# Scatters ordered only at the edges of an expert, four row buffers, and attention waits moved to their first readers

**Trace summary.** How to read it: one execution, slowest core, us unless ns; L and a number is a source line. 1 busy time by engine, 2 the same in 40 slices (tenths; PEclk the granted TensorE clock), 3 DMA queues, 4 the chain that set the end, 5 groups by cost and what they waited for, 6 DMA issues and landing times. The chain is left out here.

```text
span 1747.2 us, 23350 instructions
## 1 busy us (share of the span) xinstructions
PE 1470.3 (84%) x7010; PEld 1136.1 (65%) x7019; DVE 1038.2 (59%) x2139; ACT 772.2 (44%) x1483; POOL 568.2 (33%) x583
## 2 busy tenths in 40 slices
PE   1457787788999999999969999999999962799994
PEld 1235555566778777877857777877877841676663
DVE  6887876644556565566566565656665666832221
ACT  1435444454445454544544454544544435433331
POOL 1134433423332333233212333233333200454442
PEclk9769898989999999999979999999999986899997
DMA  4201000010000000001002000000010065255553
GB/s 169 97 25 37 25 12 0 1 58 30 19 30 12 18 30 12 30 18 57 12 1 79 20 28 17 25 18 30 12 30 0 1 227 206 54 92 90 91 87 58
DMA packets 56302, 81.07 MB, mean 46 GB/s; under 512 B 3441, under 2 KB 32625, under 8 KB 56257
## 3 DMA queue, kind: packets, MB, share of 16 engines
q1 hardware_dynamic: 47520, 60.07, 10.1%
q0 software_dynamic: 8736, 20.45, 6.7%
HBM read 61.90 MB, written 18.61 MB: 46 GB/s over the span
## 5 line engine op out<-in xcount | busy, mean ns | idle before, releaser
L657 POOL TENSOR_SCALAR probs<-probs,row_sum_inv 128x512 f32<-128x512 f32 x256 | 176.0, 694 | 482.8 <-DVE row_sum_inv L1375 482.8
L937 ACT ACTIVATE probsT_hi<-ps 128x512 fp32r<-128x512 f32 x256 | 150.7, 589 | 261.7 <-PE ps L1847 261.7
L1356 DVE CUSTOM_DVE_ANT_0 masked_scores<-ps,penalty 128x512 f32<-128x512 f32 x256 | 174.8, 683 | 48.5 <-PE ps L1688 30.9
L910 ACT ACTIVATE probs<-masked_scores,neg_max 128x512 f32<-128x512 f32 x256 | 184.6, 721 | 30.2 <-DVE neg_max L1356 29.8
L1387 DVE TENSOR_TENSOR probsT_lo<-ps,probsT_hi 128x512 fp32r<-128x512 f32 x256 | 176.5, 690 | 33.0 <-ACT probsT_hi L937 29.8
L1847 PE MATMUL ps<-ident,probs 128*128 128x128 f32 x1024 | 154.5, 274 | 1.6 <-DVE probsT_lo L1387 1.0
L1847 PEld LDWEIGHTS ps<-ident,probs 128*128 128x128 f32 x1024 | 128.4, 142 | 35.5 <-DVE probsT_lo L1387 1.2
L1403 DVE TENSOR_TENSOR oT_lo<-ps,oT_hi 128x512 fp32r<-128x512 f32 x64 | 44.3, 692 | 153.2 <-ACT oT_hi L949 153.2
L1417 DVE SCALAR_TENSOR_TENSOR x_tok<-ps,y_gate,x_tok 128x512 f32<-128x512 f32 x128 | 96.1, 751 | 63.9 <-PE ps L1688 62.1
L1686 PE MATMUL ps<-kT_hi,qT_hi 128*128 128x512 f32 x256 | 111.9, 437 | 23.3 <-POOL wq_lo L568 16.4
L1686 PE MATMUL ps<-probsT_hi,v_hi 128*128 128x512 f32 x256 | 111.6, 436 | 4.6 <-DVE probsT_lo L1387 3.7
(11 more groups left out here) (316 smaller groups left out, 3405.6 us busy)
## 6 DMA issues: line engine op xcount, KB each, us to landing
wq_raw<-in_L_xattn_Wq SPq DMA_DIRECT2D x16, 512.0 KB, 3.3
wo_raw<-in_L_xattn_Wo SPq DMA_DIRECT2D x16, 512.0 KB, 3.4
x_tok<-in_x SPq DMA_DIRECT2D x4, 1024.0 KB, 6.5
gate_up<-in_fside_BxS2xS SPq DMA_DIRECT2D x4, 1024.0 KB, 5.3
out_y<-x_tok SPq DMA_DIRECT2D x4, 1024.0 KB, 8.9
expert_raw<-in_L_ffn_gate_w SPq DMA_DIRECT2D x8, 512.0 KB, 8.3
expert_raw<-in_L_ffn_up_w SPq DMA_DIRECT2D x8, 512.0 KB, 8.8
expert_raw<-in_L_ffn_down_w SPq DMA_DIRECT2D x8, 512.0 KB, 9.1
```

Of the source, the lines that this page charges most:

```text
L657: ins = G.tensor_scalar(pr[h][:, i, :], pr[h][:, i, :], rinv[h][:, i:i + 1], 1.0, ALU.mult, ALU.mult)
L910: A.activation(pr[h][:, i, :], sm[i][:, :], ACT.Exp, bias=nbias[h][:, i:i + 1], scale=-1.0, accum_out=rsum[h][:, i:i + 1]).then_inc(s_exp[ ...
L937: A.activation(pTh[:, i, :], ps[:, 2 + i % 2, :], ACT.Copy).then_inc(s_pth, 1)
L1356: V.tensor_tensor_reduce(out=sm[i][:, :], in0=ps[:, i % 2, :], in1=pen[:, bl, :], scale=-SCALE, scalar=3.0e38, op0=ALU.add, op1=ALU.min, a ...
```

**Old kernel.**

| what | value |
|---|---|
| time, median of 3 runs | 1742.75 us (1739.22 to 1744.75) |
| the profiled execution: its own time, and its span | 1748.97 us, 1747.2 us |
| TensorE (PE) busy | 1470.3 us, 84% |
| VectorE (DVE), ScalarE (ACT), GpSimd (POOL) busy | 1038.2, 772.2, 568.2 us |
| chain that ended last, the largest share | DMA out_y<-expert_rows,row_token 10% |
| gathers and scatters on GpSimd | 39 and 39 |
| first and last write of a row buffer (L1022) | 1514.3 us, 1734.6 us |

**Reference program.**

```python
x = x + tanh(g_xattn[0]) * smooth_quant_expert(layernorm(x), fside, ctx)     # stage A
x = x + tanh(g_ffn[0])   * ternary_ffn(layernorm(x), w_fc, w_proj)           # stage B
# stage C: attention, 16 heads of 128, 8 key and value heads, text 512 x context 512, 4 batches
q = layernorm(x) @ Wq;  k = ctx @ Wk;  v = ctx @ Wv
x = x + tanh(g_xattn[1]) * (softmax(mask(q k^T / sqrt(128))) v) @ Wo
# stage D: 8 experts, top 2 of 8 for each of 2048 tokens
flat = layernorm(x)
topw, topi = top_k(softmax((norm_w * rms_norm(flat)) @ router_w.T), 2)       # topw normalized
expert_out[e] = (silu(flat @ gate_w[e]) * (flat @ up_w[e])) @ down_w[e]
x = x + tanh(g_ffn[1]) * 4 * sum over the two chosen e of topw * expert_out[e]
```

**Patch.** Three things are done.

1. The scatter of tile t always waits for the scatter of tile t - 2, and for that of tile t - 1 only where t is the first or the last tile of its expert, or an idle tile. VectorE computes for each tile the semaphore value to wait for, with six small operations more in the plan, and GpSimd reads it into a register ahead of each scatter.
2. ScalarE writes the rows of the tiles into four buffers in turn (before: two), so it waits for the scatter of tile t - 4 and not of tile t - 2.
3. In attention GpSimd splits the query weights first and signals them by a semaphore of their own. TensorE waits for them right before the first query product of the next group; before, it waited for all of the group's weights ahead of the scores. The wait for normalized probabilities stands behind the first scores, and the product of the probabilities with v waits for their high part for two of its matmuls, and for the low part ahead of the third.

```diff
+NY = 4
-    yrow = [buf(pd, f"expert_rows{i}", [P, D], FP32) for i in range(2)]
+    yrow = [buf(pd, f"expert_rows{i}", [P, D], FP32) for i in range(NY)]
...
         def scatter(t):
             i = t % 2
+            if t == 3:
+                pool.wait_ge(s_order, 1)
+            if t >= 3:
+                after = pool.value_load(order[0:1, t:t + 1], min_val=16, max_val=16 * NTILE)
             wait_alone(pool, s_yrow, LEAD + t + 1, s_passed)
-            if t:
+            if t >= 2:
+                wait_alone(pool, s_sc[i], 16 * (t // 2), s_passed)
+            if t >= 3:
+                wait_alone(pool, s_sc[1 - i], after, s_passed)
+            elif t:
                 wait_alone(pool, s_sc[1 - i], 16 * ((t + 1) // 2), s_passed)
-            G.indirect_dma_start(out_rows, ..., yrow[i][:, :], None,
+            G.indirect_dma_start(out_rows, ..., yrow[t % NY][:, :], None,
                                  bounds_check=B * S - 1, compute_op=ALU.add).then_inc(s_sc[i], 16)
...
         def rows_out(t0, pair=0):
-            if t0 >= 2:
-                act.wait_ge(s_sc[t0 % 2], 16 * (pair + t0 // 2))
-            A.activation(yrow[t0 % 2][:, :], ps[:, 6 + t0 % 2, :], ...)
+            if t0 >= NY:
+                act.wait_ge(s_sc[t0 % 2], 16 * (pair + t0 // 2 - NY // 2 + 1))
+            A.activation(yrow[t0 % NY][:, :], ps[:, 6 + t0 % 2, :], ...)
...
# the plan, on VectorE
+        V.tensor_tensor(tstep[:, :], texf[:, 1:], texf[:, 0:NTILE], ALU.subtract)
+        ch.link(V.tensor_scalar(tslot[:, :], texf[:, 0:NTILE], -1.0, NE - 1.0, ALU.mult, ALU.add))
+        V.tensor_scalar(slot_of[:, :], tslot[:, :], 0.0, None, ALU.max)
+        ch.link(V.tensor_tensor(tedge[:, 1:], tstep[:, 1:], tstep[:, 0:NTILE - 1], ALU.max))
+        ch.link(V.scalar_tensor_tensor(tedge[:, 1:], texf[:, 1:NTILE], NE - 0.5, tedge[:, 1:], ALU.is_ge, ALU.max))
+        V.scalar_tensor_tensor(order[:, 1:], tedge[:, 1:], 16.0, tbase[...], ALU.mult, ALU.add).then_inc(s_order, 1)
...
# attention, on GpSimd: group()
             if last is not None:
+                split_q(grp + 1)
                 split_k(grp + 1)
                 split_v(grp + 1)
-                split_q(grp + 1)
...
# attention, on TensorE
         def attend_part(n, i, h, bl):
+            pe.wait_ge(s_pth, n * TT + i + 1)
+            T.matmul(ps[:, 5, :], vh[bl][:, i, :], pTh[:, i, :], start=(i == 0), stop=False)
+            T.matmul(ps[:, 5, :], vl[bl][:, i, :], pTh[:, i, :], start=False, stop=False)
             pe.wait_ge(s_ptl[i % 2], LEAD + n * 2 + i // 2 + 1)
-            mm = three(ps[:, 5, :], vh[bl][:, i, :], vl[bl][:, i, :], pTh[:, i, :], pTl[:, i, :],
-                       i == 0, i == TT - 1)
+            mm = T.matmul(ps[:, 5, :], vh[bl][:, i, :], pTl[:, i, :], start=False, stop=(i == TT - 1))
...
         def group(grp, n0, m0, last, following=None):
-                pe.wait_ge(s_pn, n + 1)
-                if u == 2 and more_q:
-                    pe.wait_ge(s_w1, LEAD + grp + 2)
                 for i in range(TT):
                     if more_s:
                         scores(n + 1, i, 1 - h, nbl)
+                    if i == 0:
+                        pe.wait_ge(s_pn, n + 1)
                     turn(n, i, h)
+                    if u == 2 and more_q and i == 0:
+                        pe.wait_ge(s_wq, grp + 2)
                     if h == 0 and more_q:
                         query_part(n + 2, i, h, 1 - bl)
```

More of the change, by code:

```diff
@@ L248, in flamingo_gated_kernel @@
     colj = buf(pr_, "column_token_tile", [P, NCOL], FP32)
-    texp = buf(pr_, "tile_compare", [1, NTILE, NE], FP32)
-    texf = buf(pr_, "tile_expert_f", [1, NTILE], FP32)
+    texp = buf(pr_, "tile_compare", [1, NTILE + 1, NE], FP32)
+    texf = buf(pr_, "tile_expert_f", [1, NTILE + 1], FP32)
+    tslot = buf(pr_, "tile_slot_f", [1, NTILE], FP32)
+    tstep = buf(pr_, "tile_expert_step", [1, NTILE], FP32)
+    tedge = buf(pr_, "tile_edge", [1, NTILE], FP32)
+    tbase = buf(pr_, "tile_wait_base", [1, (NTILE - 1) // 2, 2], FP32)
     real = buf(pr_, "tile_real", [P, NTILE], FP32)
@@ L285, in flamingo_gated_kernel @@
     slot_of = buf(pd, "tile_slot", [1, NTILE], I32)
+    order = buf(pd, "scatter_order", [1, NTILE], I32)
     wrow = buf(pd, "row_weight", [P, NTILE], FP32)
@@ L370, in flamingo_gated_kernel @@
     s_w2raw = sem("c_out_weights_in")
-    s_w1 = sem("c_qkv_weights_split")
+    s_wq = sem("c_q_weights_split")
+    s_w1 = sem("c_kv_weights_split")
     s_w2 = sem("c_out_weights_split")
@@ L423, in flamingo_gated_kernel @@
     s_plan = sem("d_plan")
+    s_order = sem("d_scatter_order")
     s_wrow = sem("d_row_weights")
@@ L570, in split, with split_q, split_k @@
                 ins.then_inc(last, 1)
-        def split_k(grp):
+        def split_q(grp):
             wait_alone(pool, s_w1raw, 48 * grp + 48, s_passed)
             wait_alone(pool, s_q, LEAD + grp * 4, s_passed)
-            split(grp, 0, wkh, wkl, wk_raw)
+            split(grp, 0, wqh, wql, wq_raw, s_wq)
+        def split_k(grp):
+            split(grp, 1, wkh, wkl, wk_raw)
         def split_v(grp):
-            split(grp, 1, wvh, wvl, wv_raw)
-        def split_q(grp):
-            split(grp, 2, wqh, wql, wq_raw, s_w1)
+            split(grp, 2, wvh, wvl, wv_raw, s_w1)
         def split_out(grp):
@@ L631, in iteration @@
             if first_c:
-                split_k(0)
+                split_q(0)
             if main:
@@ L636, in iteration @@
             if first_c:
-                split_v(0)
+                split_k(0)
             slot(7)
             if first_c:
-                split_q(0)
+                split_v(0)
             if main:
@@ L688, in _ @@
         G.iota(iota_j[:, :, :], pattern=[[0, 2], [1, B * TT]], base=0, channel_multiplier=0, **small)
+        G.iota(tbase[:, :, :], pattern=[[16, (NTILE - 1) // 2], [0, 2]], base=0, channel_multiplier=0, **small)
         G.memset(onesb[:, :], 1.0)
@@ L728, in scatter @@
             i = t % 2
+            if t == 3:
+                pool.wait_ge(s_order, 1)
+            if t >= 3:
+                after = pool.value_load(order[0:1, t:t + 1], min_val=16, max_val=16 * NTILE)
             wait_alone(pool, s_yrow, LEAD + t + 1, s_passed)
-            if t:
+            if t >= 2:
[3 more added lines that the diff above has]
+            elif t:
                 wait_alone(pool, s_sc[1 - i], 16 * ((t + 1) // 2), s_passed)
-            G.indirect_dma_start(out_rows, bass.IndirectOffsetOnAxis(ap=row_tok[:, t:t + 1], axis=0), yrow[i][:, :], None,
+            G.indirect_dma_start(out_rows, bass.IndirectOffsetOnAxis(ap=row_tok[:, t:t + 1], axis=0), yrow[t % NY][:, :], None,
                                  bounds_check=B * S - 1, compute_op=ALU.add).then_inc(s_sc[i], 16)
@@ L1019, in rows_out @@
                 act.wait_ge(s_wrow, 1)
-            if t0 >= 2:
-                act.wait_ge(s_sc[t0 % 2], 16 * (pair + t0 // 2))
-            A.activation(yrow[t0 % 2][:, :], ps[:, 6 + t0 % 2, :], ACT.Copy, scale=wrow[:, bass.ds(t, 1)]).then_inc(s_yrow, 1)
+            if t0 >= NY:
+                act.wait_ge(s_sc[t0 % 2], 16 * (pair + t0 // 2 - NY // 2 + 1))
+            A.activation(yrow[t0 % NY][:, :], ps[:, 6 + t0 % 2, :], ACT.Copy, scale=wrow[:, bass.ds(t, 1)]).then_inc(s_yrow, 1)
         act.wait_ge(s_plan, 1)
@@ L1046, in _ @@
                 expert_hi(7)
[L1047 to L1051, removed]
+        loops = (NTILE - 2 - FLAT) // NY
+        with act.Fori(0, loops) as turn:
+            for i in range(NY):
+                slot(FLAT + i, turn * (NY // 2))
+        for t in range(FLAT + NY * loops, NTILE + 1):
             if t + 1 < NTILE:
@@ L1540, in _ @@
                         ALU.mult).then_inc(s_hot, 1)
-        ch.link(V.tensor_tensor(texp[:, :, :], tiles_to[0:1, None, :].broadcast_to([1, NTILE, NE]),
-                                iota_l[0:1, 0:NTILE, None].broadcast_to([1, NTILE, NE]), ALU.is_lt))
+        ch.link(V.tensor_tensor(texp[:, :, :], tiles_to[0:1, None, :].broadcast_to([1, NTILE + 1, NE]),
+                                iota_l[0:1, 0:NTILE + 1, None].broadcast_to([1, NTILE + 1, NE]), ALU.is_lt))
         V.tensor_scalar(real[:, :], iota_l[:, 0:NTILE], tiles_to[:, NE - 1:NE], None, ALU.is_le)
@@ L1545, in _ @@
         ch.link(V.tensor_reduce(texf[:, :], texp[:, :, :], AX.X, ALU.add))
-        ch.link(V.tensor_scalar(texf[:, :], texf[:, :], -1.0, NE - 1.0, ALU.mult, ALU.add))
-        V.tensor_scalar(slot_of[:, :], texf[:, :], 0.0, None, ALU.max)
+        V.tensor_tensor(tstep[:, :], texf[:, 1:], texf[:, 0:NTILE], ALU.subtract)
[3 more added lines that the diff above has]
+        ch.link(V.scalar_tensor_tensor(tedge[:, 1:], texf[:, 1:NTILE], NE - 0.5, tedge[:, 1:], ALU.is_ge, ALU.max))
+        V.scalar_tensor_tensor(order[:, 1:], tedge[:, 1:], 16.0, tbase[:, :, :].rearrange("p a b -> p (a b)"),
+                               ALU.mult, ALU.add).then_inc(s_order, 1)
         dve.wait_ge(s_inverted, 1)
@@ L1919, in _ @@
```

(2 more changed lines are left out.)

**Outcome.** New time over old: 0.9667, so faster.

The changed kernel takes 1685.57 us (1684.66 to 1686.6), against 1743.75 us (1739.22 to 1748.09) for the kernel before beside it: a ratio of 0.9667, with a 95% interval of 0.9649 to 0.9685, or 58 us off. One run of the kernel before, beside the last two experiments, took 2659.39 us at a granted clock of 0.741 and is left out of every comparison.

The account below looks back on a forecast made before the run. With scatters ordered only at edges, TensorE was to bound the loop, as it does attention. Loop 17, tail 5, query weights 15, high part 2, less 2 for costs: 37 us off 1742.75, about 1706 us, range 1693 to 1724 us.

Parts of the forecast that it names:

- The rate of the loop: Expert loop: TensorE becomes the limit, 5.2 us a tile allowed; 0.55 us on some 31 tiles gives 17 us.
- where nothing held TensorE yet: Expert loop, kernel before: a stretch with 71 matmuls in 15 us, taken as 5.07 us a tile of 24 matmuls.
- The allowance up to 5.2 us for edges and late gathers: Expert loop: TensorE's time per tile, 5.07 us, raised to 5.2 us.
- about half of the scatters would still be in order: Expert loop: about half still wait for their predecessor at 5.8 us; others follow as GpSimd issues them, near 4 us.
- The row buffers: Expert loop: they make ScalarE, then TensorE, wait for the scatter chain; four absorb the unevenness of the scatters.
- The tail: End of the loop: stays serial at about 5.5 us a step, but starts when TensorE is through; about 5 us gained.
- The query weights: Attention: waits for their low part cost TensorE 16.4 us in 14 waits; splitting them first gains 15 us.
- The low part of the probabilities: Attention: starting earlier on the probabilities' high part gives up to 3.7 us; 2 us taken.
- up to 3.7 us: Attention: the most that the earlier start on the high part of the probabilities was said to give.
- Costs: Plan and expert loop: the extra plan operations and register reads take back 1 to 2 us.
- The strongest way to the other side: Expert loop: GpSimd needs 6.4 us a tile instead of 5.77 and sets the pace; about 1750 us; chance of slower 0.03.

Follow-up runs that it names:

- the last two experiments: The changed kernel with two row buffers in place of four, 1684.89 us, and the changed kernel itself again, 1685.88 us, beside the kernel before at 1748.96 us.

**Why the prediction was right in direction and too small.**

**The main cause.** The kernel became 58 us faster (ratio 0.9667) because TensorE, which limits both stages, no longer stops at three waits: for the chain of ordered scatters in the expert loop (about 32 us), for the query weights in attention (about 19 us), and for the low part of the probabilities in attention (about 14 us). In the loop it is the order between scatters that counts, and not the number of buffers. Each of the three was measured alone: with the loop's part only the kernel took 1715.09 us, with the query weights' part only 1727.46 us, and with the high part first only 1732.5 us, beside 1746.84 us for the kernel before. Their ratios multiply to 0.9635; the whole change gave 0.9667 in one comparison and 0.9644 in another.

**The prediction named the three waits and got their sizes wrong.** It summed 17 + 5 + 15 + 2 - 2 = 37 us. The traces have 29.4 + 3.9 + 20.1 + 12.8 us and no cost to be seen. The steps that failed are two terms of that sum above all: the rate of the loop (17 us, 12 too few), and the late low part of the probabilities (2 us, 11 too few).

- *The rate of the loop: 17 us predicted, 29.4 us measured.* That order between scatters set the pace was right: with four buffers and every scatter still ordered the kernel took 1714.01 us, and its scatters were 5.7 to 5.9 us apart. The failed step was to take a stretch at the loop's start, "where nothing held TensorE yet", for TensorE's own rate: 71 matmuls in 15 us, 5.07 us a tile. In the changed kernel the first two stretches of 15 us have 68 and 71, and a later one has 76; a tile takes 4.87 us there (row writes of tiles 20 to 30: 1583.5 to 1632.2 us). At the loop's start VectorE was busy for 13.87 of 15 us, and the fourth row write (1529.91 us) already waited for a scatter, so this was no free rate. The first row writes of the kernel before show it, 4.85 and 4.92 us apart:

```profile
1514.31 0.69 ACT L1022 ACTIVATE expert_rows<-ps,row_weight 128x512 f32<-128x512 f32 x1 [0.81 <-PE ps L2023]
1519.16 0.69 ACT L1022 ACTIVATE expert_rows<-ps,row_weight 128x512 f32<-128x512 f32 x1 [0.47 <-PE ps L2023]
1524.08 0.69 ACT L1022 ACTIVATE expert_rows<-ps,row_weight 128x512 f32<-128x512 f32 x1 [0.80 <-PE ps L2023]
1529.91 0.69 ACT L1022 ACTIVATE expert_rows<-ps,row_weight 128x512 f32<-128x512 f32 x1 [1.54 <-DMA out_y<-expert_rows,row_token]
```

A tile's 18 matmuls of 512 columns at their undisturbed 0.233 us and its 6 transposes at 0.109 us make 4.85 us, which is the better floor. The allowance up to 5.2 us for edges and late gathers was not needed either. That about half of the scatters would still be in order was right (20 of the 38 behind the first start only after the one before them has landed); the others were put near 4 us with no row for it, and GpSimd issues them 3.3 us apart where nothing else holds them. The tiles 0 to 35 went from 5.78 to 4.94 us each, 0.84 us on 35 tiles, where the prediction had 0.55 us on 31.
- *The row buffers: said to pass the chain on, and to be needed to absorb the unevenness.* The first half was incomplete. ScalarE did wait for scatters, 116.8 us in 36 times, but with four buffers and full order it waited 0.8 us once and the loop was as slow as before: GpSimd's one program of gathers and scatters passes the chain on as well. The second half was wrong. With two buffers and order at the edges only, the kernel took 1684.89 us, and with four 1685.88 us on the same chip. In the trace with two buffers a tile's scatter starts 5.4 to 7.9 us ahead of the next write of its buffer (tiles 5 to 34) and has landed 0.4 to 3.1 us before it, so two buffers had room enough once the chain was gone.
- *The tail: 5 us predicted, 3.9 us measured.* The last row write now stands 16.6 us before the end, in place of 12.6 us, because the idle tiles at the end are in order as before and TensorE runs ahead of them; the last scatters are 5.4 to 6.1 us apart. That the tail would start sooner was right: the scatter of tile 35 now starts 2.4 us behind its row write, before 6.8 us.
- *The query weights: 15 us predicted, 20.1 us measured.* The step was the size taken from the list of waits, 16.4 us of idle time, less something for a stall that moves on. None moved on. Before, the starts of the two matmuls around each of the 14 waits were 1.55 to 1.57 us apart in place of 0.23 us, so each cost 1.33 us and not the 1.17 us shown as idle, and the next matmul came 0.1 us late as well: 20.0 us in all.
- *The low part of the probabilities: 2 us predicted, 12.8 us measured.* The step "up to 3.7 us" took the idle time of the matmul row for the cost. In one such wait the row shows 0.15 us or none, and the matmuls after it start 0.41 us late in all. Ahead of the matmuls with the high part, 35 of 159 starts were late by more than 0.07 us before the change; 3 are now. By their starts the 35 cost 10.3 us, and the matmul behind each was 0.11 us late as well, 3.9 us more; the 3 that are left cost 1 us, which makes a gain of 13.2 us beside the 12.8 us measured. Idle time hidden in this way was the largest relative miss of the sum.
- *Costs: 1 to 2 us predicted, none found.* The stretch from the last transpose to the first gather, with the plan's six extra operations in it, is 1.2 us shorter. The load into a register takes 0.28 us or more of GpSimd's sequencer (median 0.29 us), and a scatter still starts 0.3 us behind the gather ahead of it.
- *The strongest way to the other side*, GpSimd at 6.4 us a tile and a time of 1750 us, did not come: a gather and a scatter take GpSimd 3.3 us where nothing holds it, against 4.87 us of TensorE.

Against the 66.2 us of the four gains stand 3.3 us that unchanged code ahead of attention took longer in this trace; with attention's 33.2 us in place of its two parts, and 1.1 us from the stretches around the plan, the spans are 64.3 us apart.

The start of the tiles' matmuls at the loop's head, where two row writes are 6.2 and 5.7 us apart in the changed kernel, was not taken apart by a run. The trace shows how the first of them may come about, though no run tests it: GpSimd's issue of a gather at 1489.83 us took 3.98 us in place of 1.06 us, beside a split of expert weights on VectorE that ran from 1489.52 to 1492.87 us; the gather landed 6.4 us after its start, and TensorE waited for it at 1496.24 us. Scatters with no order at all were not tried, since tiles of two experts may add to the same row.

**What to carry to other kernels.**

When a semaphore keeps accumulating transfers in order, ask which pairs can really touch the same rows: here it is kept for the first and last tiles of 8 experts and the idle tiles, out of 39, and taking the order of the rest away gave 32 us, where more buffers alone under full order gave nothing that could be seen. The Trainium skill, "DMA: Bandwidth & Descriptors", section "Rules for kernel authors", states that an accumulating transfer reads its destination and writes it later, so that another write in between is lost; no run here shows such a loss, and the order at edges is kept for it.

The cost of a wait on TensorE is the distance between the starts of the matmuls around it, less the undisturbed distance; in this kernel with the next matmul's delay a long wait cost 1.43 us and showed 1.17 us as idle, and the short ones cost some 12.8 us in all and showed 3.7 us. Where one operand of a three-part product is late, put the parts that don't need it first. For the floor of a stage, add up its matmuls at their undisturbed distances instead of trusting its quickest stretch.

**What the hardware showed that was not expected.**

- A stretch of TensorE at 97% busy still held 4% fewer matmuls than one at 100% (478 and 498 in 100 us of attention), and one at 91% held 17% fewer (63 and 76 in 15 us of the loop), all at a granted clock of 1.00.
- Two accumulating scatters in flight at a time slow each other little. In the changed kernel (tiles 2 to 35) the 11 that start at least 0.5 us before the one ahead of them has landed take a median of 4.98 us to land, and the other 23 take 4.75 us. In its repeat on the other chip it is 5.13 and 4.87 us.
- GpSimd's issue of a gather or scatter that started while VectorE's 3.35 us split of expert weights ran lasted until 0.9 to 1.5 us after that split's end: 4.53, 3.98, 2.69 and 3.29 us at the start of the loop, in place of 1.59 us for a scatter and 1.06 us for a gather. No run was made to test it.
